# Conv, attention and mixture kernel: image loaded once, weight products and fillers placed by stage

### Which function is being tuned?

```python
x = x + conv(_gn(x), mat1, mask, Alpha)      # einsum('bchw,ocr,rhw->bohw', x, mat1 * Alpha, mask), 8 masks
x = x + attn1(_gn(x))                        # 64 channels, softmax over 256 positions, 1x1 output conv
t = _to_tokens(x)                            # 256 tokens x 64 channels an image
t = t + attn2(_ln_t(t))                      # 8 heads of 8, 4 key heads, rope, causal
t = t + ffn2(_ln_t(t))                       # 8 experts, top 2, exact gelu, hidden 256
t = t + attn3(_ln_t(t))                      # 1 head of 64, causal
t = t + ffn3(_ln_t(t))                       # 8 experts, top 2 of softmax, own layer norm, exact gelu
# _gn: 32 groups of two channels over 16x16; _ln_t: over the 64 channels; every stage is residual
```

### What was edited?

- The second copy of the image is not loaded; a shuffle between partitions gives the partner's statistics, and epsilon enters the aggregation of statistics as an extra triple, in the group norms and all layer norms, so that no step adds it. The scale goes onto the eight alphas, and ScalarE scales the convolution's weights in four steps.
- The second group norm sends its statistics times four sign patterns through one product and aggregates the result in one step.
- In attention 1 the scores stand ahead of the centred weights and the first weights; the products of gate weights and biases (`bias_products`) come from attention 2 to attention 1, from a pack of their own.
- The four weight products of the third layer (`first_weights(1, e)`) go from the end of attention 2 into the first two mixtures, and VectorE copies them out.
- The hidden products of a mixture are issued in two parts of four experts' blocks, woven with the output products and with the steps of attention 3; the gates of the first mixture are made and spread earlier.
- Fillers: 13 instead of 7 at the start, none in attention 2, single ones around attention 3, and their operand is a constant of the framework instead of a filled tile. The explicit exponential ahead of attention 3 on ScalarE is gone.

```diff
-    "ident": (("ident", 128), ("groupavg", 128), ("signs", CONTRASTS), ("fold", C)),
+    "front": (("fold", C), ("groupavg", 128), ("signs", MEMBERS - 1)),
+    "ident": (("ident", 128),),
     "attn1": (("wq1", C), ("wk1", DUP * C), ("bq1", 1), ("bk1", 1), ("bo1", 1)),
     "attn1v": (("wv1", DUP * C), ("wo1", DUP * C), ("bv1", 1)),
     "attn2": (("wqkv", (QK + NKV) * HD), ("rope", 2 * HALF * HD), ("wo2", C), ("mask_mn", 128), ("mask_nm", 128)),
-    "late": (("wg2", E), ("wg3", E), ("bg2", E), ("bg3", E), ("b1_2", E * CH), ("b1_3", E * CH), ("b2_2", EP), ("b2_3", EP),
+    "bias": (("b1_2", E * CH), ("b1_3", E * CH), ("wg2", E), ("wg3", E), ("bg2", E)),
+    "late": (("bg3", E), ("b2_2", EP), ("b2_3", EP),
              ("lng", E), ("lnb", E * CH), ("iota", E), ("wq3", DUP * C), ("wk3", C), ("wv3", C)),
 }
+TUPLE = 3
...
         def keep_warm(pe, at, count):
 
-            moving = zeros[:, :].unsqueeze(1).to_broadcast([128, 4, 128])
+            one = nc.const_aps.tensor(1.0, [128, 1], BF16)
             for _ in range(count):
-                pe.matmul(bank(at), zeros[:, :], moving, start=True, stop=True, skip_group_check=True)
+                pe.matmul(bank(at), one.to_broadcast([128, 128]), one.to_broadcast([128, 512]), start=True, stop=True, skip_group_check=True)
 
 
         def ln_moments(dve, ch, i, h):
-            ch.step(dve.bn_stats(st[:, i, h, :], tokens(i, h)))
+            ch.step(dve.bn_stats(st[:, i, h, 0:2 * TUPLE], tokens(i, h)))
             ch.done()
-            ch.step(dve.bn_aggr(mv[:, i, h, :], st[:, i, h, :]))
-            ch.done()
-            dve.tensor_scalar(lvar[:, i, h, 0:1], mv[:, i, h, 1:2], TWICE_EPS if i == 3 else LN_EPS, None, ALU.add).then_inc(n.mv[i], 1)
+            dve.bn_aggr(mv[:, i, h, :], st[:, i, h, :]).then_inc(n.mv[i], 1)
 
         def ln_root(gp, i, h):
 
             gp.wait_ge(n.mv[i], h + 1)
-            gp.tensor_tensor(lrstd[:, i, h, 0:1], lvar[:, i, h, 0:1], nhalf[:, 0:1], ALU.pow).then_inc(n.rstd[i], 1)
+            gp.tensor_tensor(lrstd[:, i, h, 0:1], mv[:, i, h, 1:2], nhalf[:, 0:1], ALU.pow).then_inc(n.rstd[i], 1)
...
+        def mix_turned_copy(dve, k):
+            dve.wait_ge(m.xp_ps, k + 1)
+            dve.tensor_copy(xpT[:, k, :], bank(ROUTE_BANK)[:, 0:PX]).then_inc(m.xpT, 1)
...
-        def mix_hidden(pe, k, step):
+        def mix_hidden(pe, k, step, part):
 
             l = k // HALF
-            pe.wait_ge(m.xpT, k + 1)
-            if step == 0 and k % HALF == 0:
-                pe.wait_ge(s.w1[l], 2)
-                pe.wait_ge(ld.b1[l], (32, 32)[l])
-            if k == 0 and step == 1:
-                pe.wait_ge(s.w1[1], 2)
-            if k:
-                pe.wait_ge(m.hid, 4 * (k - 1) + 2 * step + 2)
-            for i in range(2 * CH):
+            if part == 0:
+                pe.wait_ge(m.xpT, k + 1)
+                if step == 0 and k % HALF == 0:
+                    pe.wait_ge(s.w1[l], 2)
+                    pe.wait_ge(ld.b1[l], 32)
+                if k:
+                    pe.wait_ge(m.hid, 4 * (k - 1) + 2 * step + 2)
+            for i in range(CH * part, CH * part + CH):
                 e, c = 2 * step + i // CH, i % CH
                 for r in range(2):
                     last = pe.matmul(bank(HID_BANK + 2 * step + r)[:, PX * i:PX * i + PX], wc1[l][half_rows(r), e, 128 * c:128 * c + 128],
                                      xpT[half_rows(r), k, :], start=True, stop=True)
-            last.then_inc(m.h, 1)
+            if part == 1:
+                last.then_inc(m.h, 1)
...
-        W1_BANKS = ((7, 1), (4, 5))
+        W1_BANKS = ((1, 7), (0, 0))
 
         def w1_at(l, e):
             return bank(W1_BANKS[l][e // 2])[:, HID * (e % 2):HID * (e % 2) + HID], e % 2 == 0
 
-        WARM = {"start": 7, "masks": 2, "variance": 2, "moments": 1, "group": 2, "first_scores": 1, "first_values": 1,
-                "second_scores": 1, "third_scores": 2, "third_probabilities": 1, "third_values": 3, "third_turned": 1, "third_query": 1}
+        WARM = {"start": 13, "masks": 1, "variance": 2, "convolved": 1, "group": 4}
         MASK_BANKS = (1, 2, 3, 5)
-        FILLS = 10
+        FILLS = 15
...
-            sp.dma_start(Xg[:, 0:HW], a["x"][:, 0:HW]).then_inc(ld.x, 16)
-            sp.dma_start(Xg[:, HW:], a["x"][:, HW:2 * HW]).then_inc(ld.partner, 16)
+            sp.dma_start(Xg[:, :], a["x"][:, 0:HW]).then_inc(ld.x, 16)
+            sp.dma_start(packs["conv"][:, :], a["conv"]).then_inc(load["conv"], 16)
+            sp.dma_start(packs["front"][:, :], a["front"]).then_inc(load["front"], 16)
+            sp.dma_start(packs["attn1"][:, :], a["attn1"]).then_inc(load["attn1"], 16)
             sp.dma_start(packs["ident"][:, :], a["ident"]).then_inc(load["ident"], 16)
-            sp.dma_start(packs["attn1"][:, :], a["attn1"]).then_inc(load["attn1"], 16)
             sp.dma_start(packs["attn1v"][0:C, :], a["attn1v"][0:C, :]).then_inc(load["attn1v"], 16)
+            sp.dma_start(packs["bias"][:, :], a["bias"]).then_inc(load["bias"], 16)
...
+            gp.wait_ge(s.gn1_mv, 1)
+            gp.wait_ge(s.fills, FILLS)
+            gp.tensor_tensor(rstd0[:, :], mv0[:, 1:2], nhalf[:, 0:1], ALU.pow).then_inc(s.gn1_rstd, 1)
             gp.wait_ge(load["conv"], 16)
-            gp.tensor_tensor(conv_a[:, :, :], part("conv", "m1").rearrange("p (j o) -> p j o", j=NJ),
-                             part("conv", "alpha").unsqueeze(2).to_broadcast([128, NJ, C]), ALU.mult).then_inc(s.conv_a, 1)
-            gp.wait_ge(s.gn1_var, 1)
-            gp.wait_ge(s.fills, FILLS)
-            gp.tensor_tensor(rstd0[:, :], var0[:, :], nhalf[:, 0:1], ALU.pow).then_inc(s.gn1_rstd, 1)
+            gp.wait_ge(s.gn1_rstd, 1)
+            gp.tensor_scalar(conv_g[:, :], part("conv", "alpha"), rstd0[:, 0:1], None, ALU.mult).then_inc(s.conv_g, 1)
+            gp.wait_ge(load["front"], 16)
+            sign = part("front", "signs")
+            for i, factor in ((0, 1.0), (1, -1.0)):
+                gp.tensor_scalar(by_side[:, :, i:i + 1].rearrange("p k i -> p (k i)"), sign[:, 0:2], factor, 1.0, ALU.mult, ALU.add).then_inc(s.sides, 1)
+            gp.wait_ge(s.sides, 2)
+            gp.tensor_tensor(member[:, :, :], by_side[:, 0, :].unsqueeze(2).to_broadcast([128, 2, 2]),
+                             by_side[:, 1, :].unsqueeze(1).to_broadcast([128, 2, 2]), ALU.mult).then_inc(s.member, 1)
+            gp.tensor_scalar(cent[:, :], fold, 1.0 / C, None, ALU.subtract).then_inc(s.cent, 1)
+            gp.tensor_scalar(less0[:, :], fold, fold[:, 0:1], None, ALU.subtract).then_inc(s.cent, 1)
             gp.wait_ge(load["ident"], 16)
-            gp.tensor_scalar(cent[:, :], fold, 1.0 / C, None, ALU.subtract).then_inc(s.cent, 1)
             gp.tensor_copy(ident16[:, :], ident).then_inc(s.casts, 1)
-            gp.wait_ge(s.gn2_var, 1)
-            gp.tensor_tensor(rstd1[:, :], gvar[:, :], nhalf[:, 0:1], ALU.pow).then_inc(s.gn2_rstd, 1)
-            gp.tensor_scalar(less0[:, :], fold, fold[:, 0:1], None, ALU.subtract).then_inc(s.cent, 1)
...
             ln_root(gp, 1, 0)
+            mix_spread(gp, 0)
+            ln_root(gp, 1, 1)
+            ln_root(gp, 2, 0)
+            mix_spread(gp, 1)
             gp.wait_ge(s.w1[1], 2)
             gp.wait_ge(s.b1T, 1)
             for r in range(2):
                 gp.dma_start(wc1[1][C * r:C * r + 1, :, :],
                              b1T[E * (2 + r):E * (3 + r), :], accum_op=ALU.add).then_inc(ld.b1[1], 16)
-            ln_root(gp, 1, 1)
-            mix_spread(gp, 0)
-            ln_root(gp, 2, 0)
-            mix_spread(gp, 1)
...
-            pe.wait_ge(s.conv_w, 1)
             for j in range(NJ):
+                pe.wait_ge(s.conv_w, j + 1)
                 pe.wait_ge(s.xm, j + 1)
...
-            keep_warm(pe, 0, WARM["moments"])
-            pe.wait_ge(s.gn2_mv, 2)
-            pe.matmul(bank(5)[:, 0:2 + CONTRASTS], part("ident", "groupavg"), mv1[:, :], start=True, stop=True).then_inc(s.gn2_ps, 1)
-
-            keep_warm(pe, 0, WARM["group"])
-
+            pe.wait_ge(s.gn2_st, 2)
+            pe.matmul(bank(5)[:, 0:MEMBERS * 2 * TUPLE], part("front", "groupavg"), by_member[:, :, :].rearrange("p m t -> p (m t)"),
+                      start=False, stop=True, skip_group_check=True).then_inc(s.gn2_ps, 1)
...
+            def bias_products():
+                pe.wait_ge(load["bias"], 16)
+                pe.wait_ge(load["ident"], 16)
+                pe.wait_ge(s.cent, 2)
+                at = columns("bias", "b1_2").start
+                pe.transpose(bank(1)[0:2 * E * CH, C:C + PX], packs["bias"][:, at:at + 2 * E * CH], ident)
+                at = columns("bias", "wg2").start
+                pe.matmul(bank(1)[0:C, 2:2 + 2 * E], less0[0:C, :], packs["bias"][0:C, at:at + 2 * E], start=True, stop=False, skip_group_check=True)
+                pe.matmul(bank(1)[0:C, 2:2 + E], ident[0:1, 0:C], part("bias", "bg2")[0:1, :], start=False, stop=True, skip_group_check=True)\
+                    .then_inc(s.wg_ps, 1)
+
```

(244 more changed lines are left out.)

346 lines of the change are left out of this document (175 added, 171 removed).

### What does the profiler show before the change?

How to read it: one execution, slowest core, us unless ns; L and a number is a source line. 1 busy time by engine, 2 the same in 40 slices (tenths; PEclk the granted TensorE clock), 3 DMA queues, 4 the chain that set the end, 5 groups by cost and what they waited for, 6 DMA issues and landing times.

```text
span 84.2 us, 1720 instructions; the slowest of 8 cores (79.1 to 84.2 us)
## 1 busy us (share of the span) xinstructions
PE 72.7 (86%) x668; PEld 48.8 (58%) x668; DVE 36.5 (43%) x134; ACT 31.8 (38%) x72; POOL 19.5 (23%) x54
## 2 busy tenths in 40 slices
PE   5996999999979996999579099994999899899970
PEld 2231895645537653565368078893774388689750
DVE  0283042132733484340592612275267757558051
ACT  0702021335250416209947220156811049825800
POOL 7207009710220000000470400005002450650200
PEclk9999999999975999659995555599999999999999
DMA  1889999700000000000000000000000000000000
GB/s 27 146 211 184 231 228 243 261 27 0 0 0 0 0 0 0 8 4 0 4 6 2 0 12 0 0 0 0 0 8 0 0 0 0 0 0 8 16 0 16
DMA packets 2100, 3.45 MB, mean 41 GB/s; under 512 B 580, under 2 KB 1580, under 8 KB 2092
## 3 DMA queue, kind: packets, MB, share of 16 engines
q1 hardware_dynamic: 1872, 3.20, 16.6%
q10 hardware_dynamic: 156, 0.14, 0.7%
q0 software_dynamic: 64, 0.01, 0.2%
HBM read 3.26 MB, written 0.07 MB: 40 GB/s over the span
## 4 chain that ended last, share of the span: by engine, by line
PE 52%; issue 27%; DVE 9%; POOL 8%; ACT 1%; DVEq 0%; POOLq 0%; ACTq 0%
PE PS L383 11%; PE PS L301 9%; POOL ln_rstd L244 3%; PE PS L404 3%; PE PS L231 3%; PE PS L357 3%; PE PS L659 3%; PE PS L627 2%; DVE ln_st L235 2%; PE PS L275 2%; DVE ln_mv L237 1%; POOL m_spread L351 1%; PE PS L479 1%; PE PS L284 1%; DVE ln_var L239 1%
## 5 line engine op out<-in xcount | busy, mean ns | idle before, releaser
L244 POOL TENSOR_TENSOR ln_rstd<-ln_var,nhalf 128x1 f32<-128x1 f32 x8 | 4.4, 552 | 43.6 <-DVE ln_var L239 43.6
L231 PE MATMUL PS<-zeros 128*128 128x512 bf16 x24 | 10.3, 536 | 1.0 <-POOL zeros L532 1.0
L383 PE MATMUL PS<-m_hid,w 128*64 128x128 f32 x128 | 10.7, 317 | 0.0
L301 PE MATMUL PS<-m_xT,wc 64*128 64x128 f32 x128 | 10.5, 296 | 0.0
L308 ACT ACTIVATE m_hid<-PS 128x512 f32<-128x512 f32 x16 | 8.8, 592 | 4.2 <-PE PS L301 4.2
L383 PEld LDWEIGHTS PS<-m_hid,w 128*64 128x64 f32 x128 | 8.2, 158 | 1.6 <-issue 1.1
L301 PEld LDWEIGHTS PS<-m_xT,wc 64*128 64x128 f32 x128 | 9.0, 198 | 0.1
L393 DVE SCALAR_TENSOR_TENSOR m_tmp<-PS,pack_late,m_gb 128x128 f32<-128x128 f32 x16 | 4.9, 346 | 8.6 <-PE PS L383 6.3
L357 PE MATMUL PS<-pack_ident,m_spread 128*128 128x128 f32 x16 | 3.1, 323 | 3.6 <-POOL m_spread L351 3.6
L231 PEld LDWEIGHTS PS<-zeros 128*128 128x128 bf16 x24 | 2.5, 121 | 4.3 <-issue 2.9
L1056 DVE TENSOR_REDUCE b_turned<-PS 128x8 f32<-128x1024 f32 (+1 forms) x2 | 3.5, 1760 | 3.0 <-PE PS L735 2.6
(11 more groups left out here) (194 smaller groups left out, 126.5 us busy)
## 6 DMA issues: line engine op xcount, KB each, us to landing
w<-in_w_dram SPq DMA_DIRECT2D x4, 256.0 KB, 8.3
w<-in_w_dram SPq DMA_DIRECT2D x2, 512.0 KB, 10.7
Xg<-in_x_dram SPq DMA_DIRECT2D x2, 128.0 KB, 2.9
pack_attn<-in_attn_dram SPq DMA_DIRECT2D x1, 240.0 KB, 7.0
pack_late<-in_late_dram SPq DMA_DIRECT2D x1, 180.0 KB, 9.1
pack_ident<-in_ident_dram SPq DMA_DIRECT2D x1, 161.5 KB, 4.5
pack_conv<-in_conv_dram ACTq DMA_DIRECT2D x1, 130.0 KB, 4.7
pack_attn<-in_attn_dram SPq DMA_DIRECT2D x1, 97.5 KB, 4.6
```

The costliest lines, as they stand in the source:

```text
L231: pe.matmul(bank(at), zeros[:, :], moving, start=True, stop=True, skip_group_check=True)
L244: gp.tensor_tensor(lrstd[:, i, h, 0:1], lvar[:, i, h, 0:1], nhalf[:, 0:1], ALU.pow).then_inc(n.rstd[i], 1)
L301: last = pe.matmul(bank(HID_BANK + 2 * step + r)[:, PX * i:PX * i + PX], wc1[l][half_rows(r), e, 128 * c:128 * c + 128], xpT[half_rows(r), ...
L383: last = pe.matmul(y_at(p)[half_rows(i), :], w2[l][:, e, c, :], hid[:, k, CH * e + c, :], start=(c == 0), stop=(c == CH - 1), skip_group_c ...
```

### How long did it take before?

| | us |
|---|---|
| median of 3 runs | 88.46 (86.53 to 89.15) |
| the profiled execution's own time | 85.97 |
| its span on the slowest core (core 2) | 84.2 |
| spans of the 8 cores | 79.1 to 84.2 |
| busy in core 2: TensorE, VectorE, ScalarE, GpSimd | 72.7, 36.5, 31.8, 19.5 |
| share of the chain that ended last: TensorE, issue, VectorE, GpSimd | 52%, 27%, 9%, 8% |

### What was predicted before the run?

Each stage was taken as bound by a serial chain through VectorE, ScalarE and GpSimd into the next TensorE product. Terms 0.8 + 0.5 - 1.3 + 2.5 + 2.0 + 1.1 = 5.6 us off 88.46 gave 82.8 us, range 79.8 to 86.8.

### Faster or slower?

Run time went down by 16.4%.

The kernel after takes 72.78 us (median of 4 runs, 72.73 to 72.87) against 88.08 us (86.53 to 89.15): ratio 0.8356, 95% interval 0.8259 to 0.8453. That is 15.3 us faster; the forecast range ended at 79.8. Some executions of a program on all 8 cores are slower as a whole, with one half of the cores at a lower clock, and the ratio leaves these out: by it the kernel before takes 87.1 us and the gain is 14.3 us.

The account below looks back on a forecast made before the run.

Parts of the forecast that it names:

- front: Start of kernel: half the image loaded, four alphas scaled, 13 fillers; convolution starts near 7.6 instead of 8.40 us, 0.8 saved.
- second group norm: Second group norm: loses two small VectorE steps, 0.5 us saved.
- centred weights: Attention 1: centring the weights, hidden behind the group norm before, moves ahead of the turned probabilities; 1.3 us lost.
- attention 2 to the mixture: Attention 2 to first mixture: four weight products, their copies and small products leave the path; turn 2.5 us earlier.
- gates: First mixture: gate goes first and outputs start before it, removing TensorE's 2.20 us idle for spread gates; 2.0 us saved.
- layer norms: Layer norms: each drops a step of 0.15 us and its handover; 1.1 us saved on six in the chain.
- the rival: Whole kernel: exposed 1.3 us table load, front delayed 1 us, half clock costing 5 us; 90.3 us, chance of slower 0.04.

### Why was the prediction wrong: the clock was two thirds of the gain?

**The main cause.** The change made the kernel 15.3 us faster, and some 10 us of that are TensorE running at 2.4 instead of 1.2 GHz, where its granted clock had been 0.50 or its products had taken up to twice their time. Fillers alone show it: the kernel before, with 13 instead of 7 filler products at its start and 19 more in its gaps, and all of its own work as it was, fell from 88.86 to 79.92 us. The remaining 7.1 us to 72.78 are the moved work, and about 2.5 us of them are again clock, as the fillers did not hold it everywhere: the cores of that kernel that held it through spanned 75.3 and 75.4 us, its slowest 77.8, and the cores of the kernel after span 69.8 to 70.9. So the structure is worth 4.4 to 5.6 us at most, as up to 1 us of this is a delay by four of the added fillers, and the clock the rest. The change bought the clock in at least two places: with the 13 fillers at the start (given to the kernel before alone, they took it from 88.41 to 83.51 us) and by closing the gap ahead of the first mixture's gates (opened again, it cost the kernel after 3.8 us, half of it clock).

**The sum of 5.6 us for the structure** (front 0.8, second group norm 0.5, centred weights -1.3, attention 2 to the mixture 2.5, gates 2.0, layer norms 1.1) came close to the 4.4 to 5.6 us at equal clock, but partly by luck, as its terms missed both ways. "At equal clock" compares the kernel after with the core of the filled kernel before that kept its clock and spanned 75.3 us. By parts:

- *Front, 0.8 us saved up to the convolution.* In the slowest cores it started at 8.14 instead of 8.40 us, so 0.3. The forecast's own terms, mask products at 6.2 us and 1.2 and 0.4 us behind them, come to 7.8 and not to the 7.6 it used, and two fillers in 1.04 us do not give 2.1 us for six more. The masks came at 6.40, but three fillers and the first product stood behind them. The true gain of the 13 fillers was not seen: convolution products of 1.37 instead of 1.98 us, and full rate in all of attention 1.
- *Group norm, 0.5 us saved.* From its first statistics (10.43 us, after 9.55) to the normed image (13.44, after 12.03) it went from 3.01 to 2.48 us. But at equal clock the old group norm takes 2.57 us, so the new steps are worth 0.1 us and the clock the rest: the right number for the wrong reason.
- *Centred weights, 1.3 us lost in attention 1.* At equal clock attention 1, from the normed image to its end, went from 7.00 to 8.48 us, so 1.5 us lost, with the small bias products that came there as well. Right in kind and nearly in size. At equal clock the new order is 0.55 us behind at the end of attention 1; what the traces of before and after show there as 1.8 us gained (22.27 to 20.51) is clock.
- *Attention 2 to the mixture, 2.5 us.* At equal clock the first mixture's turn came 2.8 us earlier, and so the way from attention 1 to it was 3.4 us shorter. The four weight products account for 1.4 us of it (put back alone, they moved the turn from 27.7 to 29.1 us after the mask products). The 1.0 us gained between the first and the second exponentials is the length of the small products that stood there in the old order (29.3 to 30.3 us): most went to attention 1, one behind the second exponentials. The other 1.0 us was not taken apart.
- *Gates, 2.0 us.* At equal clock the stretch from the first mixture's turn to the first turn of attention 3 went from 14.3 to 12.1 us, although the four weight products now stand in it. With the gates put back where they were, the kernel took 76.59 us, 3.8 us more: 1.9 us are the gap, which was worth its width, and up to 2.8 us in a core are clock.
- *Layer norms, six steps, 1.1 us.* Each norm is 0.18 us shorter (from statistics to root 0.72 and 0.54 us), but the stretch from the first turn of attention 3 to the end, which holds three of them, went from 24.1 to 24.8 us at equal clock, as more output and hidden products were put between the steps of attention 3. How much of this term reached the end no run shows.

**The step that failed** is the one that was not in the sum. The prediction noted that the cores spanned 79.1 to 84.2 us by their clock, and used it only for the rival, as a risk: fewer fillers in attention 2 would let the clock sink. It counted gaps by their width, and 13 fillers as a delay of the masks. It said in its first sentence that TensorE is busy "at half clock" in part, and gave this no term in the sum. But the trace of before had the price of both: all eight cores fell to 0.50 in the first mixture, for 3 to 10 us. In the slowest core this began near 44.5 us, ahead of the wait of 2.20 us and behind one of 1.05 us, and lasted through that wait to 54.7 us; in three others it began about 1 us behind the wait of 2.20 us. And its fillers, one form throughout, took 1.04 us for two at 13.7 us and 0.81 us for three at 65 us. What the runs showed in its place is some 10 us of clock. The Trainium skill, page "TensorE: Matmul & The Clock Gate", section "Part 1: The HAM clock gate", says that "the default state is throttled, and activity releases the throttle"; by that rule the front had to be read as a half-rate stretch that a longer busy run would end. The traces agree: with 13 fillers at the start the mask products took 0.69 us in all eight cores, in the kernel before (given nothing else) as in the kernel after, and with 7 they had taken 1.16 us in five of the eight cores of the kernel before. The other three (0.69 to 0.90 us) had come to full rate by then, and lost it between 7.4 and 8.0 us, at the end of a wait of 1.5 to 1.6 us for the convolution's weights.

**The rival**, 90.3 us (its own terms of 1.3, 1 and 5 us on top of 82.8 come to 90.1), was built on three fears. The missing explicit exponential exposed nothing: the table load stood ahead of the wait and ran under other work, ending 0.65 us before the maxima were ready.

```profile
48.22 1.28 ACT L467 ACT_TABLE_LOAD   x1
50.15 0.37 ACT L467 ACTIVATE a_P<-PS,a_nmx 128x128 f32<-128x128 f32 x1 [0.65 <-DVE a_nmx L463]
```

The 13 fillers did delay the front, and by more than the 1 us that was feared: with 7 of them in the kernel after, a core that had full rate all the same spanned 68.3 us instead of 69.8 to 70.9. But five of that execution's eight cores came to full rate late and spanned 75.8 to 76.2 us, so the 13 pay for the slowest core. And the fillers missing in attention 2 did no harm: TensorE waited there for 0.64 us at most, and its clock stayed at 1.00.

### What carries over to other kernels?

Read the granted clock and the duration of equal products (fillers are a good gauge: 0.21 or 0.42 us each here) through every stage and every core before a sum is made, and give the clock a term of its own with a sign. Compare two cores from a product that both have and not from the start of the span, where the fillers differ in length. A gap on TensorE is worth its width plus what the work behind it loses at half rate, here 1.9 us and, in cores that lose the clock, 1.4 to 2.8 us. The cheap test is to fill the gaps of the kernel before with products that nothing reads: that tells within one run roughly how much of a plan is structure and how much is clock, as far as the fillers hold the clock and delay nothing themselves.

### What did the runs show of the hardware that had not been expected?

- The granted clock in the records reads 1.00 in the first stretches while TensorE works at half rate. In core 3 of the kernel after with 7 fillers it reads 1.00 throughout, the core spans 76.0 us, and its products of equal form take 1.97 us where core 2's take 1.09. In the front the durations are to be trusted, not the clock row:

```profile
12.00:18.00 6.00, 6.00 (x28) 3.10 (x27) 1.44 (x4) 1.23 (x5) 3.22 (x11) 1.00 0.91 247
```

- Eight cores with the same program and the same waits do not fare alike: 7 fillers gave 68.3 us in one and 76.0 in another, and 2.00 us of idle TensorE cost the clock in seven of eight cores in one execution and in four to six in the others.
- The clock also fell behind short waits. In the kernel before with all fillers, core 0 lost it near 22 us, where its longest recorded wait is 0.52 us, and core 7 with the same waits did not:

```profile
21.39 0.61 PE L713 MATMUL PS<-b_wc,b_rawT 64*128 64x224 f32 x2 [0.52 <-ACT wc L896]
21.93 0.80 PE L719 MATMUL PS<-mask_mn,ident 128*128 128x256 bf16 x4
22.53 0.63 PE L231 MATMUL PS<-zeros 128*128 128x512 bf16 x1
```

What decides there was not tested, and stays open.
